# Separate scratch buffers for the rotary step: two raw tiles in the K stage, a raw and a swap tile of their own in the attention stage

## The chip, the cores and the metric

One Trainium2 chip, all 8 cores. Each core runs the same program on its own sequence of 4096 tokens (one of a batch of 8); the cores exchange nothing. The metric is the device time of the slowest core in microseconds. Each core has a matrix engine (TensorE, PE in the profile), a vector engine (VectorE, DVE), a scalar engine (ScalarE, ACT), and two engines that here only issue transfers (SyncE, SP, and GpSimd, POOL). They run beside each other and are ordered by semaphores.

## The reference

One transformer layer with attention and a mixture of experts in parallel, on `x` of shape (8, 4096, 1024):

```
xn = layernorm(x)
q, k, v = xn @ wq.T, xn @ wk.T, xn @ wv.T
q, k = rotary(q), rotary(k)               # pairs of neighbouring features
attn = softmax(q @ k.T / 32) @ v @ wo.T
ffn  = 2 shared experts(xn) + top-2 of 16 routed experts(xn)
out  = x + attn + ffn
```

The rotary step on a pair (a, b) of features is (a cos - b sin, a sin + b cos). The kernel writes it as raw * C + swap(raw) * S, where swap exchanges the two features of each pair and S carries the sign.

## The kernel before

The program is built by a planner class: each operation is appended to the list of its engine, in the order in which the Python code emits it, and each engine works through its list in that order. Dependences are written out through buffer records (`Buf`, lines 107 to 128). A record holds the writers and the readers of one generation of a buffer. `begin()` returns both lists, as the waits of the next writer, and empties them; `wrote` and `read` add to them; `rd()` returns the writers. The record goes by the name of the tile that was allocated, so two slices of one tile that are used under one name share one record.

Four stages follow each other, and each begins with a wait of every engine for everything before it (`new_phase`):

- `phase_b1`, from 0 to 468 us: layer norm of the 8 token tiles of 512, transposes, and K by features (`Kfm`). Loop `tt` runs over 9 rounds: in each, the tile `tt` is normalised and transposed while the 8 chunks `j` of K of the tile before it are projected. The last round has no tile to normalise and only projects.
- `phase_b2`, to about 768 us: V for all tokens, while GpSimd's queue converts the expert weights to bf16 in memory.
- `phase_d`, to 2592 us: attention. Loop `qt` runs over 8 query tiles of 512. Each begins with the router's logits and the projection of Q in 8 chunks `j`, then goes through 4 subtiles of 128 queries: scores, exponential, transposes of P, P times V, scaling into `Ot`, its transposes, the output projection, a copy into `att[h]` and its store to memory (`attn_sp`), for both halves `h`.
- `phase_f`, to the end: the experts and the sum.

The rotary step is `rope_step` (lines 428 to 477), used by the K and the Q projection. For a chunk whose projection (8 matmuls of 128x512) has ended in a PSUM bank it emits: `te`, a copy to `raw` on ScalarE; `tm`, a matmul of `raw` with the swap matrix on TensorE; `tv`, a copy of its result to `swp` on VectorE; `t1`, raw times cosine; `t2`, swp times sine in place; `t3`, the sum into `Kfm` or `qfm`; the last three on VectorE too. The step of chunk j is emitted after the projection of chunk j+1, so TensorE runs projection j+1 ahead of `tm` of chunk j. The cosine and sine tables of a chunk are loaded on SyncE's queue into `ct[j % 2]` and `st[j % 2]`, each load after the last reader of its buffer.

In `phase_b1` `raw` is the one tile `kraw`, `swp` is `kswp`, and t1 goes to a third tile `kt1`. In `phase_d` the tile `d_sc2` of 128x1024 serves three uses: its left half is `qraw`, its right half `qswp`, and the whole is `Ot`. All go under the name `"d_sc2"`, so `braw` and `bswp` in `rope_step` are the same record. The waits of te and t1 there are these:

```
te = P.op("S", "copy", raw[:, :], self.pb[bank][:, :],
          waits=self.pbf[bank].rd() + braw.begin(), inc="S")
...
t1 = P.op("V", "tensor_mul", dsl, raw[:, :], ctile[:, :],
          waits=braw.rd() + bct.rd() + list(dst_w), inc="V")
```

The output tiles `att[0]` and `att[1]` have their own tiles `d_at0` and `d_at1`.

Of the kernel before, what the change touches and what calls it, by code (L numbers as in the profile page):

```python
# [11 lines left out]
BF16 = mybir.dt.bfloat16  # L12
# [5 lines left out]
D = 1024  # L18
# [112 lines left out]
class Builder:  # L131
# [130 lines left out]
    def phase_b1(self):  # L262
# [8 lines left out]
                    for i in range(2)]  # L271
        xnt_b = [self.sb("b_xnt%d" % i, [128, NCH * 512], BF16)
                 for i in range(2)]
        kraw = self.sb("b_kraw", [128, 512], BF16)
        kswp = self.sb("b_kswp", [128, 512], BF16)
        kt1 = self.sb("b_kt1", [128, 512], BF16)
        ct = [self.sb("b_ct%d" % i, [128, 512], F32) for i in range(2)]
        st = [self.sb("b_stl%d" % i, [128, 512], F32) for i in range(2)]
# [60 lines left out]
        def emit_xn(tt, s4):  # L339
                p = s4 % 2  # L340
                xb, bxb = x_sub[p], self.B("b_x%d" % p)
                xn_tok, bxn = xn_tok_b[p], self.B("b_xntok%d" % p)
                bnb, nbr = self.B("b_nbr%d" % p), nbr_b[p]
                txn = P.op("V", "tensor_scalar", xn_tok[:, :], xb[:, :],
                           nbr[:, 1:2], nbr[:, 0:1], ALU.mult, ALU.add,
                           waits=bxn.begin() + self._xn_w[p], inc="V")
                bxn.wrote(self.mark("V", txn))
                bxb.read(self.mark("V", txn))
                bnb.read(self.mark("V", txn))
# [21 lines left out]
        for tt in range(self.NTT + 1):  # L371
            cur = tt if tt < self.NTT else None
            prv = tt - 1 if tt >= 1 else None
            if cur is not None:
                self._wxt[cur % 2] = self.B("b_xnt%d" % (cur % 2)).begin()
            pend = None
            tgrp = 0
            for j in range(NCH):
                if cur is not None and j % 2 == 0:
                    emit_ln(cur, j // 2)  # L380
                if prv is not None:
                    pcs = j % 2
                    xnt_p = xnt_b[prv % 2]
                    bxt_p = self.B("b_xnt%d" % (prv % 2))
                    bct, bst = self.B("b_ct%d" % pcs), self.B("b_stl%d" % pcs)
                    tc1 = self.yd(ct[pcs][:, :],
                                  self.ctab_d[prv, :, j * 512:(j + 1) * 512],
                                  waits=bct.begin())
                    bct.wrote(tc1)
                    tc2 = self.yd(st[pcs][:, :],  # L390
                                  self.stab_d[prv, :, j * 512:(j + 1) * 512],
                                  waits=bst.begin())
                    bst.wrote(tc2)
                    bank = (2, 3, 6, 7)[j % 4]
                    tproj = self.mm_group(
                        bank, self.pb[bank][:, :],
                        [(wkT[:, c * D + j * 128:c * D + j * 128 + 128],
                          xnt_p[:, c * 512:(c + 1) * 512]) for c in range(NCH)],
                        waits=bxt_p.rd() + [tok_wk])
                    bxt_p.read(self.mark("T", tproj))  # L400
                    if pend is not None:
                        self.rope_step(*pend, tbuf=(kt1, self.B("b_kt1")))
                    pend = (bank, kraw, kswp, ct[pcs], st[pcs],
                            "b_kraw", "b_kswp", "b_ct%d" % pcs,
                            "b_stl%d" % pcs, 4 + (j % 2),
                            self.Kfm, j * S + prv * 512, "Kfm")
                if cur is not None and j >= 2:
                    if j % 2 == 0:
                        emit_xn(cur, j // 2 - 1)
                    elif j == 7:  # L410
                        emit_xn(cur, 3)
                    emit_trans(cur, tgrp)
                    tgrp += 1
            if prv is not None:
                self.rope_step(*pend, tbuf=(kt1, self.B("b_kt1")))
            if cur is not None:
                while tgrp < 8:
                    emit_trans(cur, tgrp)
                    tgrp += 1
                xnt_c = xnt_b[cur % 2]  # L420
                bxt_c = self.B("b_xnt%d" % (cur % 2))
                tsp = self.ad(self.xnsp_d[cur, :, :], xnt_c[:, :],
                              waits=bxt_c.rd())
                bxt_c.read(tsp)
                self._xnsp_toks.append(tsp)
# [101 lines left out]
    def phase_d(self):  # L527
# [5 lines left out]
                for h in range(2)]  # L533
        xnt = self.sb("d_xnt", [128, NCH * 512], BF16)
        qfm = self.sb("d_qfm", [128, NCH * 512], BF16)
        qraw = None
        qswp = None
        ct = [self.sb("d_ct%d" % i, [128, 512], F32) for i in range(2)]
        st = [self.sb("d_stl%d" % i, [128, 512], F32) for i in range(2)]
        Pb = [self.sb("d_P0", [128, S], BF16)]  # L540
# [7 lines left out]
        comb = [self.sb("d_comb%d" % i, [128, NE], BF16) for i in range(2)]  # L548
        r6 = [self.sb("d_r%d" % i, [128, 1], F32) for i in range(5)]
        cbt = self.sb("d_cbt", [16, 512], BF16)  # L550
        sc2 = self.sb("d_sc2", [128, D], BF16)
        Ot = sc2
        att = [self.sb("d_at%d" % i, [128, 512], BF16) for i in range(2)]
        nmh = [self.sb("d_nmh%d" % i, [128, 1], F32) for i in range(2)]
        lpart = self.sb("d_lp", [128, 8], F32)
        lall = self.sb("d_la", [128, 1], F32)
        nmp = self.sb("d_nmp", [128, 1], F32)

        self._at_toks = []
        qraw = sc2[:, 0:512]  # L560
        qswp = sc2[:, 512:1024]
        tok_wq = self.gload([(wqT[:, :], self.wT_d["wqT"]),
                             (rws[:, :], self.rw_d)])
        tok_wo = [self.gload([(woTh[h][:, :], self.woT_d[h])])
# [31 lines left out]
        for qt in range(self.NTT):  # L596
# [25 lines left out]
            pend = None  # L622
            for j in range(NCH):
                pcs = j % 2
                bct, bst = self.B("d_ct%d" % pcs), self.B("d_stl%d" % pcs)
                tc1 = self.yd(ct[pcs][:, :],
                              self.ctab_d[qt, :, j * 512:(j + 1) * 512],
                              waits=bct.begin())
                bct.wrote(tc1)
                tc2 = self.yd(st[pcs][:, :],  # L630
                              self.stab_d[qt, :, j * 512:(j + 1) * 512],
                              waits=bst.begin())
                bst.wrote(tc2)
                bank = (6, 7, 2, 3)[j % 4]
                tproj = self.mm_group(
                    bank, self.pb[bank][:, :],
                    [(wqT[:, c * D + j * 128:c * D + j * 128 + 128],
                      xnt[:, c * 512:(c + 1) * 512]) for c in range(NCH)],
                    waits=bxt.rd() + [tok_wq])
                bxt.read(self.mark("T", tproj))  # L640
                if pend is not None:
                    qfm_w[pend[0]] = self.rope_step(*pend[1:], dst_w=wq0)
                pend = (j, bank, qraw, qswp, ct[pcs], st[pcs],
                        "d_sc2", "d_sc2", "d_ct%d" % pcs,
                        "d_stl%d" % pcs, 4 + (j % 2),
                        qfm, j * 512, "d_qfm")
            qfm_w[pend[0]] = self.rope_step(*pend[1:], dst_w=wq0)
# [7 lines left out]
            for s4 in range(4):  # L655
# [102 lines left out]
                        ptv_tok[kc_t] = self.mark("V", tptv)  # L758
                self.pbf[2].wrote(self.mark("T", tpv[0]))
                self.pbf[3].wrote(self.mark("T", tpv[1]))  # L760
                bO = self.B("d_sc2")
                wO = bO.begin()
                tevs = []
                for h in range(2):
# [21 lines left out]
                    bOT.wrote(self.mark("V", tv))  # L786
                for h in range(2):
                    pat = h
                    bat = self.B("d_at%d" % pat)
                    wat = bat.begin()  # L790
                    bank = 4 + h
                    twv = self.mm_group(
                        bank, self.pb[bank][:, :],
                        [(OT[:, c * 512 + s4 * 128:c * 512 + s4 * 128 + 128],
                          woTh[h][:, c * 512:(c + 1) * 512])
                         for c in range(NCH)],
                        waits=bOT.rd() + [tok_wo[h]])
                    bOT.read(self.mark("T", twv))
                    tve = P.op("V", "tensor_copy", att[pat][:, :],
                               self.pb[bank][:, :],  # L800
                               waits=self.pbf[bank].rd() + wat, inc="V")
                    self.bank_read(bank, self.mark("V", tve))
                    bat.wrote(self.mark("V", tve))
                    t0 = qt * 512 + s4 * 128
                    tsp = self.yd(
                        self.atsp_d[t0:t0 + 128, h * 512:h * 512 + 512],
                        att[pat][:, :], waits=bat.rd())
                    bat.read(tsp)
                    self._at_toks.append(tsp)
# [478 lines left out]
```

How the kernel before makes its waits and increments, by code:

```python
    def replay(self, eng_name, eng, sems):  # L93
        for meth, args, kw, waits, incs, drain in self.ops[eng_name]:
            if drain:
                eng.drain()
            for s, v in waits:
                eng.wait_ge(sems[s], v)
            if meth == "_wait_only":
                continue
            inst = getattr(eng, meth)(*args, **kw)
            for s, amt in incs:
                inst = inst.then_inc(sems[s], amt)
```

## Time and profile before

| | |
|---|---|
| three runs | 4399.02, 4469.96 (median), 4926.54 us |
| profiled execution, its own time | 4394.64 us |
| its span on the slowest core (core 2) | 4393.1 us |
| TensorE matmul busy | 3513.7 us (80%) |
| VectorE busy | 1473.0 us (34%) |
| ScalarE busy | 606.2 us (14%) |
| mean granted TensorE clock, core 2 | 0.901 of full speed |

Busy times are sums over the instructions of one engine, so matmuls that overlap in the pipeline count once where they overlap. An engine's idle time costs something only where the engine is on the path that sets the end; which wait ended last is read from the trace, and that is what the rows further down show. In them `d_sc` is the tile `d_sc2` (buffer numbers are left out of names), `pb` is a PSUM bank, and every instruction stands at line 101, the planner's helper.

### The profile page before, as it was taken

To read this page: it belongs to the slowest core of one execution; us is meant where nothing else is said; L and a number is where in the kernel's file an instruction comes from. 1 tells how busy PE (TensorE), PEld (TensorE's weight loads), DVE (VectorE), ACT (ScalarE), POOL (GpSimd) and SP (SyncE) were. 2 spreads that over 40 slices of the span, in tenths; PEclk is the share of its full clock that TensorE was granted. 3 is DMA by queue.
4 is the path that set the end of the run, shared out by engine and by line. 5 is a ranking of instruction groups with operands and counts; after the bars stand their busy time and mean duration, and the time that the engine had idled before them with its cause. 6 is when DMAs were issued, how large, how long until landed. Compare 5 with 4: busy or idle time off the path is not lost.

```text
span 4393.1 us, 49454 instructions; the slowest of 8 cores (4375.3 to 4393.1 us)
## 1 busy us (share of the span) xinstructions
PE 3513.7 (80%) x15904; PEld 1522.9 (35%) x15904; DVE 1473.0 (34%) x3681; ACT 606.2 (14%) x1507; POOL 23.6 (1%) x50
## 2 busy tenths in 40 slices
PE   3555453787878787878787859999999999999998
PEld 1111121333333333333333324444444444444443
DVE  3555100433433434343333423232323232323131
ACT  2222110111111111111111111010101010101010
POOL 0000000000000000000000000000000000000000
PEclk8777776988988898989898979999999999999999
DMA  4444899101010101010101045343434343434342
GB/s 121 132 135 127 150 132 135 50 7 52 6 54 5 53 6 52 7 51 8 51 7 43 6 101 192 108 174 114 175 113 173 115 171 108 178 107 177 104 170 89
DMA packets 110219, 412.59 MB, mean 94 GB/s; under 512 B 13312, under 2 KB 21760, under 8 KB 87312
## 3 DMA queue, kind: packets, MB, share of 16 engines
q1 hardware_dynamic: 105520, 359.06, 24.9%
q0 software_dynamic: 3296, 41.98, 7.2%
q10 hardware_dynamic: 1152, 8.39, 0.5%
q8 instruction: 135, 2.21, 0.2%
q14 instruction: 116, 0.95, 0.1%
HBM read 415.57 MB, written 58.85 MB: 108 GB/s over the span
## 4 chain that ended last, share of the span: by engine, by line
PE 69%; DMA 11%; DVE 9%; issue 6%; ACT 4%; DVEq 1%; SPq 0%; ACTq 0%; POOL 0%; POOLq 0%
PE pb L101 69%; DMA wdr_bf<-wdr 6%; DMA f_wd<-wdr_bf 3%; DVE d_sc L101 2%; ACT d_P L101 2%; DVE b_st L101 1%; DVE d_OT L101 1%; DVE b_kswp L101 1%; ACT d_sc L101 1%; DMA f_wgu<-wgu_bf 1%; DVE d_qfm L101 1%; DMA b_x<-x 1%; DMA d_rws<-rw 1%; DMA c_wvT<-wvT 1%; DVEq L98 1%
## 5 line engine op out<-in xcount | busy, mean ns | idle before, releaser
L101 PE MATMUL pb<-f_xnt,f_wgu 128*128 128x512 bf16 x4096 | 907.9, 380 | 28.0 <-DMA f_xnt<-xn_sp 18.8
L101 PE MATMUL pb<-Vs,d_PT 128*128 128x512 bf16 x2048 | 553.5, 408 | 91.2 <-DVE d_PT L101 91.2
L101 PEld LDWEIGHTS pb<-f_xnt,f_wgu 128*128 128x128 bf16 x4096 | 392.0, 98 | 513.8 <-issue 59.7
L101 PE MATMUL pb<-f_wd,f_h 128*128 128x512 bf16 x2048 | 461.3, 383 | 34.5 <-DMA f_wd<-wdr_bf 19.4
L101 PE MATMUL pb<-Kfm,d_qfm 128*128 128x512 bf16 x2048 | 461.3, 387 | 11.7 <-ACT d_cbt L101 11.7
L101 DVE CAST d_PT<-pb 128x128 bf16<-128x128 f32 x1024 | 289.6, 290 | 235.4 <-PE pb L101 235.4
L101 DVE SCALAR_TENSOR_TENSOR f_uu<-pb,f_cb 128x512 bf16<-128x512 f32 x256 | 176.9, 691 | 564.4 <-PE pb L101 564.4
L101 ACT ACTIVATE f_sg<-pb 128x512 bf16<-128x512 f32 x256 | 152.8, 597 | 1320.0 <-PE pb L101 1229.1
L101 PEld LDWEIGHTS pb<-f_wd,f_h 128*128 128x128 bf16 x2048 | 195.3, 98 | 300.5 <-issue 86.0
L101 PEld LDWEIGHTS pb<-Kfm,d_qfm 128*128 128x128 bf16 x2048 | 202.0, 99 | 261.7 <-issue 33.8
L101 PEld LDWEIGHTS pb<-Vs,d_PT 128*128 128x128 bf16 x2048 | 172.8, 104 | 242.2 <-issue 127.9
L101 PE MATMUL pb<-identS,d_P 128*128 128x128 bf16 x1024 | 229.9, 230 | 23.1 <-ACT d_P L101 23.1
L101 DVE TENSOR_TENSOR f_acc<-pb,f_x 128x512 f32<-128x512 f32 x64 | 43.9, 686 | 531.4 <-PE pb L101 507.3
L101 PE MATMUL pb<-c_wvT,c_xnt 128*128 128x512 bf16 x512 | 127.5, 416 | 117.8 <-DMA c_xnt<-xn_sp 90.2
L101 ACT ACTIVATE d_P<-pb,d_nmp 128x512 bf16<-128x512 f32 x256 | 172.5, 685 | 316.3 <-PE pb L101 316.3
L101 PE MATMUL pb<-d_woTh,d_OT 128*128 128x512 bf16 x512 | 180.1, 529 | 17.7 <-DVE d_OT L101 17.7
L101 PE MATMUL pb<-b_xnt,b_wkT 128*128 128x512 bf16 x512 | 166.5, 486 | 4.1 <-ACT b_xnt L101 4.1
L101 PE MATMUL pb<-identS,b_xntok 128*128 128x128 bf16 x256 | 50.3, 260 | 146.6 <-DVE b_xntok L101 116.8
L101 PEld LDWEIGHTS pb<-identS,d_P 128*128 128x128 bf16 x1024 | 106.1, 104 | 164.2 <-issue 65.8
L101 DVE TENSOR_REDUCE d_la<-d_lp 128x1 f32<-128x8 f32 x32 | 5.2, 161 | 388.8 <-ACT d_P L101 388.8
L101 PE MATMUL pb<-d_xnt,d_wqT 128*128 128x512 bf16 x512 | 134.6, 414 | 0.0
L101 PE MATMUL pb<-d_sc,pswapS 128*128 128x512 bf16 x64 | 25.8, 403 | 122.8 <-ACT d_sc L101 122.8
(89 smaller groups left out, 2315.7 us busy)
## 6 DMA issues: line engine op xcount, KB each, us to landing
f_wgu<-wgu_bf SPq DMA_DIRECT2D x126, 1024.0 KB, 4.9
f_wd<-wdr_bf SPq DMA_DIRECT2D x128, 512.0 KB, 3.4
b_x<-x SPq DMA_DIRECT2D x32, 512.0 KB, 5.3
b_ct<-ctab SPq DMA_DIRECT2D x64, 256.0 KB, 3.4
b_stl<-stab SPq DMA_DIRECT2D x64, 256.0 KB, 3.8
wgu_bf<-wgu POOLq DMA_DIRECT2D x16, 1024.0 KB, 31.6
d_ct<-ctab SPq DMA_DIRECT2D x64, 256.0 KB, 3.0
d_stl<-stab SPq DMA_DIRECT2D x64, 256.0 KB, 4.2
```

What stands on the lines that cost most here:

```text
L98: eng.wait_ge(sems[s], v)
L101: inst = getattr(eng, meth)(*args, **kw)
```

## The change

In the K stage `kraw` becomes two tiles that alternate with the chunk, each with its own record. In the attention stage `d_sc2`, `d_at0` and `d_at1` go; `Ot` becomes a tile of its own (`d_O`), and `qraw` and `qswp` become two tiles with a record each. The attention-output tiles `att[0]` and `att[1]` are now these same two tiles, under these same records. Arithmetic, loops and the order of the operations are untouched; the bytes allocated in the attention stage stay the same, and in the K stage 1 KB per partition is added.

```
-        kraw = self.sb("b_kraw", [128, 512], BF16)
+        kraw = [self.sb("b_kraw%d" % i, [128, 512], BF16) for i in range(2)]
...
-                    pend = (bank, kraw, kswp, ct[pcs], st[pcs],
-                            "b_kraw", "b_kswp", "b_ct%d" % pcs,
+                    pend = (bank, kraw[j % 2], kswp, ct[pcs], st[pcs],
+                            "b_kraw%d" % (j % 2), "b_kswp", "b_ct%d" % pcs,
...
-        sc2 = self.sb("d_sc2", [128, D], BF16)
-        Ot = sc2
-        att = [self.sb("d_at%d" % i, [128, 512], BF16) for i in range(2)]
+        Ot = self.sb("d_O", [128, D], BF16)
+        qraw = self.sb("d_qraw", [128, 512], BF16)
+        qswp = self.sb("d_qswp", [128, 512], BF16)
+        att = [qraw, qswp]
+        att_n = ["d_qraw", "d_qswp"]
...
-        qraw = sc2[:, 0:512]
-        qswp = sc2[:, 512:1024]
...
-                        "d_sc2", "d_sc2", "d_ct%d" % pcs,
+                        "d_qraw", "d_qswp", "d_ct%d" % pcs,
...
-                bO = self.B("d_sc2")
+                bO = self.B("d_O")
...
-                    bat = self.B("d_at%d" % pat)
+                    bat = self.B(att_n[pat])
```

## Rows read from the trace of the kernel before

**Rows 1.** Attention stage by windows: stretch, us, busy by engine (instructions), TensorE clock, DMA.
```profile
768.00:2592.00 1824.00, 1423.83 (x6718) 631.70 (x6716) 712.76 (x2269) 244.60 (x705) 4.16 (x8) 0.89 0.10 28
```

**Rows 2.** Waits of TensorE, attention stage: who waited for whom, us, times, longest.
```profile
PE pb L101 <- ACT d_sc L101: 122.8, 56, 3.7
```

**Rows 3.** Waits of ScalarE in the K stage.
```profile
ACT b_kraw L101 <- DVE b_kt L101: 17.7, 14, 2.8
```

**Rows 4.** Timeline, one Q step: start, us, engine, operation, out<-in, count [idle before <-releaser].
```profile
1001.80 0.38 PE L101 MATMUL pb<-d_sc,pswapS 128*128 128x512 bf16 x1 [1.96 <-ACT d_sc L101]
...
1002.02 1.89 PE L101 MATMUL pb<-d_xnt,d_wqT 128*128 128x512 bf16 x8
...
1003.22 0.69 DVE L101 TENSOR_TENSOR d_qfm<-d_sc,d_ct 128x512 bf16<-128x512 bf16 x1 [0.17 <-DVE d_sc L101]
...
1004.62 0.43 DVE L101 TENSOR_TENSOR d_qfm<-d_qfm,d_sc 128x512 bf16<-128x512 bf16 x1
...
1005.13 0.59 ACT L101 CAST d_sc<-pb 128x512 bf16<-128x512 f32 x1 [3.47 <-DVE d_qfm L101]
...
1005.86 0.38 PE L101 MATMUL pb<-d_sc,pswapS 128*128 128x512 bf16 x1 [1.96 <-ACT d_sc L101]
```

**Rows 5.** Timeline, one step of the last K tile, where only the projection runs.
```profile
450.14 0.38 PE L101 MATMUL pb<-b_kraw,pswapS 128*128 128x512 bf16 x1 [0.56 <-ACT b_kraw L101]
...
450.69 0.69 DVE L101 CAST b_kswp<-pb 128x512 bf16<-128x512 f32 x1 [0.24 <-PE pb L101]
451.30 0.68 DVE L101 TENSOR_TENSOR b_kt<-b_kraw,b_ct 128x512 bf16<-128x512 bf16 x1
451.89 0.69 DVE L101 TENSOR_TENSOR b_kswp<-b_kswp,b_stl 128x512 bf16<-128x512 bf16 x1
...
452.07 0.59 ACT L101 CAST b_kraw<-pb 128x512 bf16<-128x512 f32 x1 [2.07 <-DVE b_kt L101]
452.66 0.33 SPq L101 DMA_DIRECT2D b_stl<-stab  x1
...
452.80 0.38 PE L101 MATMUL pb<-b_kraw,pswapS 128*128 128x512 bf16 x1 [0.56 <-ACT b_kraw L101]
```

**Rows 6.** Swap matmuls: count, ns min/median/max, first to last start; Q tiles, K's last tile.
```profile
L101 PE MATMUL pb<-d_sc,pswapS x8: 376/377/582, 771.6 to 800.0; 128*128 128x512 bf16 x8
...
L101 PE MATMUL pb<-d_sc,pswapS x8: 376/377/584, 2363.1 to 2391.5; 128*128 128x512 bf16 x8
...
L101 PE MATMUL pb<-b_kraw,pswapS x8: 376/376/585, 444.8 to 464.2; 128*128 128x512 bf16 x8
```

**Rows 7.** The late sine table: timeline, its load (KB, us to landing), attention stage's sine loads.
```profile
458.16 0.69 DVE L101 TENSOR_TENSOR b_kswp<-b_kswp,b_stl 128x512 bf16<-128x512 bf16 x1 [0.78 <-DMA b_stl<-stab]
...
b_stl<-stab SPq DMA_DIRECT2D x1, 256.0 KB, 5.3
...
d_stl<-stab SPq DMA_DIRECT2D x62, 256.0 KB, 4.2
```

**Rows 8.** Chain that ended last: start, us, matmuls: scores of first and third subtile.
```profile
800.03 16.47 PE pb L101 x66
...
1350.11 14.03 PE pb L101 x65
...
2392.75 15.21 PE pb L101 x65
```

**Rows 9.** Windows: the projection of the third Q tile, and the stretch behind it.
```profile
1226.00:1254.00 28.00, 13.48 (x58) 5.11 (x56) 16.80 (x28) 3.52 (x6) 0.00 (x0) 0.96 0.42 113
1254.00:1259.00 5.00, 3.62 (x10) 1.26 (x11) 2.48 (x5) 0.84 (x2) 0.00 (x0) 0.55 0.17 46
```

**Rows 10.** Timeline: output stores and the next tile's first copy; landing, us min/median/max.
```profile
984.89 2.89 SPq L101 DMA_DIRECT2D attn_sp<-d_at  x2
...
996.27 0.59 ACT L101 CAST d_sc<-pb 128x512 bf16<-128x512 f32 x1 [8.17 <-PE pb L101]
...
DMA to landing us min/median/max: 1.7/1.7/3.6
```

More of the change, by code:

```diff
@@ L535, in phase_d @@
         qfm = self.sb("d_qfm", [128, NCH * 512], BF16)
-        qraw = None
-        qswp = None
         ct = [self.sb("d_ct%d" % i, [128, 512], F32) for i in range(2)]
```

## The prediction

> **What bounds the kernel now.** I began with the busy table and the table of stages: TensorE is the busiest engine, and in the attention stage, which fills 1824 us of the 4393.1 us span, it is busy for 1424 us [rows 1]. So the question for any edit of the rotary step is whether TensorE waits there. The list of who waited for whom, cut to that stage, answers it: TensorE stood 122.8 us, in 56 waits, for ScalarE's copy of a projected Q chunk (`d_sc` is the tile that holds `qraw`) [rows 2]. 56 is 8 query tiles times 7, every chunk of a tile but its first. I then read one such step in the timeline [rows 4], and looked for the same step without the extra wait. The kernel contains one: the last K tile, where no layer norm is left to interleave, runs the same rotary step with separate raw and swapped tiles [rows 5].
>
> **The step, name by name.** Call the operations of one rotary step te (ScalarE copies the projection out of PSUM), tm (TensorE's pair-swap matmul), tv (VectorE copies the swap out), t1, t2 (VectorE multiplies by cosine, by sine) and t3 (adds). TensorE issues projection j+1 before tm of j, so te of j+1 has its input early. In rows 4 tm starts at 1001.80, the eight projection matmuls follow at 1002.02 and take 1.89, so TensorE's work ends 2.11 after tm began; the next tm starts at 1005.86. The step lasts 4.06 and TensorE idles 1.96 of it. What ended last is te at 1005.13, and its wait names t3 (1004.62 + 0.43): raw and swap share one buffer record, so te waits for all readers and writers of both. t1 also waits for tv (its 0.17), for the same reason.
>
> **Attention stage, the term that counts.** With separate records te waits for t1 alone, and t1 for te. The new cycle is the one of rows 5: tm to tv 0.55 (450.14 to 450.69), tv to t1 0.61, t1 to te 0.77 (451.30 to 452.07), te to the next tm 0.73: 2.66. The same engines run the same tile sizes here; D's t1 is 0.69 where K's is 0.68, so 2.67. Next in line: VectorE's four operations, 0.69 + 0.68 + 0.69 [rows 5] + 0.43 [rows 4], fill 2.49 of the 2.67; t2 and t3 keep their place, now off the cycle, and TensorE's 2.11 lies under it. With t2 and t3 gone from the path, VectorE would be late next, 0.18 behind. Two results bound the mean gap. Undisturbed it is 2.67. The whole last K tile took 444.8 to 464.2 for 7 gaps, 2.77, because one sine table came 0.78 late [rows 6, 7]. I take 2.72, the middle, since D's tables land in 4.2 us and the late one of K took 5.3 [rows 7]. Before, the eight tiles needed 28.4 us six times, 28.8 and 29.0 from first to last tm: 228.2 over 56 gaps, 4.075 [rows 6]. Saving: 56 x (4.075 - 2.72) = 75.9; bounds 73.1 and 78.7. It lies on the chain: TensorE takes its instructions in order and each stage starts only when the one before has ended, so nothing else uses up the saved time.
>
> **K stage, nearly nothing.** Doubling `kraw` frees te from t1 of the previous step. ScalarE waited for that 17.7 us in 14 waits [rows 3]. Seven of them are the last tile's, 2.07 or more each [rows 5], 14.5; so at most 3.2 us are left for the seven tiles before it, once a tile, in the last chunk. What TensorE does next there are transposes of a tile that VectorE normalises behind the previous rotary step; that covers these waits, and I count them at nothing (3.2 if it did not). In the last tile VectorE becomes the pace: 2.49, about 2.53 with its wait on itself, against 2.66, so 7 x 0.13 = 0.9, if the tables keep up. Bounds: 0 and 4.1.
>
> **The parts without a price.** `Ot` gets its own tile and the two attention-output tiles move onto `qraw` and `qswp`; byte sizes stay, no instruction is added. Two waits appear. The first te of a tile now waits for the store of the last attention output, and tv for the second half's. The store is issued at 984.89, that te runs at 996.27, and stores land in 1.7, at most 3.6 [rows 10]: 11.4 us of cover by the router and two projections. Behind te nothing else is queued on ScalarE but the next te; TensorE would wait in tm. In the other direction the first output copy waits for t1 and t3 of the last chunk, which the tile's scores, softmax and second product lie behind. On SyncE's queue the table loads of chunk j+2 go out after t1 and t2 of chunk j as before, only closer together.
>
> **The clock, a small plus.** The first 65 matmuls after the projection take 126.8 us over the eight tiles, where an undisturbed run of 65 takes 14.03, 112.2 in all: 14.5 us too long [rows 8]; the granted clock is 0.96 inside the projection and falls to 0.55 in the thin stretch at its end, where only two tm and a small transpose run [rows 9]. In the last tile that stretch runs from two gaps less 2.11 before the last tm (2391.5 - 8.15 + 2.11 = 2385.5) to the first score at 2392.75, some 7.3 us; two gaps in it lose 1.35 each, about a third. I take 4 us back, an estimate between 0 and 14.5. The Trainium skill (TensorE: Matmul & The Clock Gate, Part 1) says that the throttled clock is the default and that activity releases it; by that rule the gain lies on this side of zero, and the fall to 0.55 agrees.
>
> **Sum.** 75.9 + 0.9 + 4 = 80.8 us off the profiled execution's 4394.64: 4313.8, or 1.84% less. That execution lies at the low end of the runs shown (4399.02, 4469.96, 4926.54); an execution stretched as the median one is would come to about 4388.
>
> **Rivals.**
> A, the forecast: 4307 (78.7 + 0.9 + 8) to 4322 (73.1 alone).
> B, the tables become the pace. The sine tile is reloaded into its own buffer every second step. Its load leaves 0.77 after t2's start (451.89 to 452.66); if it lands in 5.3 [rows 7], two steps need 0.77 + 5.3 + 0.1, 3.1 a step: 56 x 0.975 = 54.6 saved, 4340. A landing of 5.8, half the rise from 4.2 to 5.3 once more, gives 3.34 and 4354. For it: one load did this in K's last tile. Against: only one of them, and at 4.2 two steps need 5.07 where 5.34 are there. The Trainium skill (DMA: Bandwidth & Descriptors, Latency and other measured facts) speaks against the change here: HBM access latency rises from 0.2 to 2 us under high load. With that 1.8 on top of 4.2 two steps would need 6.87 and the time would be 4356, an estimate; the one late load agrees in direction.
> C, the clock returns all of it: 78.7 + 0.9 + 14.5 = 94.1, 4300. For it: the thin stretch shrinks. Against: two tm with 2.67 between them and 1.3 us of transposes stay.
> D, the projection falls to 1.2 GHz. At half the clock TensorE's 2.11 would be 4.22 and the pace; in half of the gaps that leaves 28 x 1.355 - 28 x 0.145 = 34, 4361. Against: 0.96 is granted with TensorE idle half the time, and the idle share falls.
> E, slower: the store on `qraw` holds the first te of every tile. Beyond a landing of 11.4 us each further microsecond costs 8, one a tile; at 21.5 the gain of 80.8 is gone, and at 32.5 the kernel is 2% slower, 4483. The longest landing is 3.6.
> F, the change does not do what it says: some other shared record keeps te behind t3, and only K's 0.9 remains, 4394. Against it the lists in the code, and rows 5, where the step with separate records shows the wait on t1.
>
> **How the numbers follow.** Chances: A 0.57, B 0.14, C 0.17, D 0.05, E 0.02, F 0.05. The time is A's, 4314. The range runs from C less the 4.4 us between the two lowest executions shown, 4296, to B's upper end, 4354; it leaves out D, E and F, 0.12, and a little of B and C. Two per cent, about what a measurement of this kernel can tell from no change, is 88 us, that is 4307. C and the lowest edge of A lie beyond it: faster 0.25. Slower is E and a like accident, 0.03. The rest, 0.72, is within.
>
> **What would show it.** Right: TensorE's waits for the Q copy fall from 122.8 to about 45 us (six times 0.56 and once 2.3 a tile), te's releaser is the cosine product instead of the final add, and first to last tm of a tile takes 18.7 to 19.4. B would show VectorE waiting for `d_stl`; C and D the length of the first 65 score matmuls and the granted clock; E a first te that waits for `attn_sp`; F a te still released by t3. K should shrink by a microsecond, the last stage not at all. I am wrong above all if the gap is not near 2.67, or if the time saved in the tiles is given back in the scores behind them.

## The result, and the profile after

| | before | after |
|---|---|---|
| median of ten executions | 4441.64 us | 4326.36 us |
| lowest | 4397.77 us | 4317.24 us |
| profiled execution, its own time | 4394.64 us | 4318.43 us |
| its span on the slowest core (core 2 in both) | 4393.1 us | 4316.8 us |
| first to last swap matmul, 8 query tiles, mean of the cores | 229.5 us | 154.2 us |
| attention stage, first router matmul to last output projection, mean of the cores | 1814.6 us | 1742.5 us |

The ratio is 0.9794, with a 95% interval of 0.9752 to 0.9836: 2.1% faster, with the 2% bound inside the interval, so whether the gain is more than 2% stays open. The medians contain executions in which one half of the chip ran at a lower clock; the ratio, and the times given for the experiments, leave them out. The forecast was 4314 us, from 4296 to 4354.

The attention stage of core 2 in one row of the windows (columns as in [rows 1]): 1747 us where it was 1824, and TensorE is busy for nearly the same time as before.

```profile
768.00:2515.00 1747.00, 1418.71 (x6699) 629.62 (x6696) 705.03 (x2267) 244.04 (x704) 2.85 (x6) 0.89 0.09 29
```

Of the 77 us that went, 72 are TensorE's idle time and 5 its busy time. The waits of the same stage of core 2 (who waited for whom, us in all, times, longest) answer to [rows 2]:

```profile
PE pb L101 <- ACT d_qraw L101: 50.3, 55, 3.9
...
PE pb L101 <- DVE d_lg L101: 33.3, 7, 4.9
...
ACT d_qraw L101 <- DVE d_qfm L101: 128.2, 55, 5.4
...
DVE d_qswp L101 <- DMA d_stl<-stab: 5.8, 6, 3.4
```

TensorE's wait for the Q copy fell from 122.8 to 50.3 us, by 72.5; the forecast had about 45. The last line is a wait that this core did not have before: VectorE waits 5.8 us for sine tables, 3.4 of them once, in the first tile. One step in the timeline of core 2, weight loads left out, answers to [rows 4]:

```profile
993.83 0.38 PE L101 MATMUL pb<-d_qraw,pswapS 128*128 128x512 bf16 x1 [0.56 <-ACT d_qraw L101]
...
994.05 1.89 PE L101 MATMUL pb<-d_xnt,d_wqT 128*128 128x512 bf16 x8
...
994.38 0.69 DVE L101 CAST d_qswp<-pb 128x512 bf16<-128x512 f32 x1 [0.24 <-PE pb L101]
...
994.99 0.68 DVE L101 TENSOR_TENSOR d_qfm<-d_qraw,d_ct 128x512 bf16<-128x512 bf16 x1
...
995.59 0.68 DVE L101 TENSOR_TENSOR d_qswp<-d_qswp,d_stl 128x512 bf16<-128x512 bf16 x1
...
995.76 0.59 ACT L101 CAST d_qraw<-pb 128x512 bf16<-128x512 f32 x1 [2.07 <-DVE d_qfm L101]
...
996.49 0.38 PE L101 MATMUL pb<-d_qraw,pswapS 128*128 128x512 bf16 x1 [0.56 <-ACT d_qraw L101]
```

From tm to tm it is 2.66, as in [rows 5]. The copy at 995.76 starts while the sine product (995.59) still runs, 0.77 after the cosine product (994.99): it waits for that one, which also writes `d_qfm`, and no longer for the final sum. TensorE idles 0.56 of the step instead of 1.96. The swap matmuls of the first and the last Q tile and the landing of the store that now reads `d_qraw` answer to [rows 6, 10]:

```profile
L101 PE MATMUL pb<-d_qraw,pswapS x8: 376/376/604, 766.6 to 789.4; 128*128 128x512 bf16 x8
...
L101 PE MATMUL pb<-d_qraw,pswapS x8: 376/377/582, 2295.8 to 2314.5; 128*128 128x512 bf16 x8
...
DMA to landing us min/median/max: 1.7/1.7/1.8
```

Tiles now take 18.6 to 19.7, and the first one 22.8, the 3.4 us of its late table more. The chain that ended last (start, us, matmuls) answers to [rows 8]:

```profile
1008.76 16.50 PE pb L101 x65
...
1105.45 14.03 PE pb L101 x65
...
2315.74 16.66 PE pb L101 x65
```

The scores of a first subtile take 15.3 to 17.1, by tile, where those of a third take 14.03. The last ones took 15.21 before and 16.66 now. Added over the eight tiles, the first ones went from 126.8 to 129.4 on this core. (The table of the experiments ends the same segment at the first transpose of P; counted so, this core has 124.7 and 127.3.) That is the part of the forecast that went the other way.

Where the 76.3 us of core 2's span went (4393.1 to 4316.8): 0.9 in the K stage, 3.4 in the V stage, 71.0 in the attention stage and 1.0 behind it. In the mean of the cores the span fell by 77.0: 0.9 ahead of the attention stage, 72.1 in it and 4.0 behind it. The change touches neither the V stage nor the last one; ahead of the attention stage single cores moved by +7.7 to -6.9, and what lies behind it takes 1804.6 to 1817.1 in the mean of the cores in the runs below, whatever the edit. So the experiments are compared by their sums inside the attention stage, and single times only beside them.

### The profile page after: what moved, and what is told of

The parts are those of the page before. It is cut to its first block, busy times and chain, and to the rows that moved or that the text cites. A ratio compares the mean times of both kernels' runs of the same rounds, so it can differ in the third digit from the quotient of the medians.

```text
span 4316.8 us, 49439 instructions; the slowest of 8 cores (4291.5 to 4316.8 us)
## 1 busy us (share of the span) xinstructions
PE 3508.5 (81%) x15904; PEld 1521.5 (35%) x15904; DVE 1466.5 (34%) x3681; ACT 605.5 (14%) x1507; POOL 23.6 (1%) x50
## 4 chain that ended last, share of the span: by engine, by line
PE 69%; DMA 13%; DVE 8%; issue 6%; ACT 3%; DVEq 0%; SPq 0%; ACTq 0%; POOLq 0%
PE pb L101 69%; DMA wdr_bf<-wdr 6%; DMA f_wd<-wdr_bf 3%; ACT d_P L101 2%; DMA d_stl<-stab 2%; DVE b_st L101 1%; DMA f_wgu<-wgu_bf 1%; DVE d_OT L101 1%; DVE b_kswp L101 1%; DVE d_O L101 1%; DVE d_qfm L101 1%; DMA b_x<-x 1%; DVE b_xntok L101 1%; DMA c_wvT<-wvT 1%; DVEq L98 0%
## 5 line engine op out<-in xcount | busy, mean ns | idle before, releaser
L101 PE MATMUL pb<-c_wvT,c_xnt 128*128 128x512 bf16 x512 | 124.7, 409 | 112.0 <-DMA c_xnt<-xn_sp 82.5
L101 PE MATMUL pb<-d_woTh,d_OT 128*128 128x512 bf16 x512 | 180.5, 529 | 17.5 <-DVE d_OT L101 17.5
L101 PE MATMUL pb<-f_xnt,f_wgs 128*128 128x512 bf16 x512 | 121.0, 379 | 0.0
```

Of the source, the lines that this page charges most:

```text
L101: inst = getattr(eng, meth)(*args, **kw)
```

## The experiments

The table gives sums over the eight query tiles, worked out from the matmul records and averaged over the 8 cores, in us. "Swaps" is first to last tm; "router" is from the first router matmul to the first Q projection; "first scores" is the score segment of the first subtile (eight undisturbed ones are 110.5); "out proj." is from the first output-projection matmul to the next scores or router. Each row is one execution; e1 to e4 ran on one chip, e5, e7, e10 and e11 on another. In the changed kernel the stage takes 1739.1 to 1746.1 by core, so a difference of 1 or 2 us between two rows says nothing.

| | swaps | router | first scores | P and P times V | out proj. | stage |
|---|---|---|---|---|---|---|
| before | 229.5 | 42.3 | 124.2 | 736.9 | 194.2 | 1814.6 |
| after | 154.2 | 42.4 | 126.8 | 737.5 | 194.6 | 1742.5 |
| e1_records | 154.2 | 42.3 | 127.5 | 735.9 | 194.0 | 1740.5 |
| e2_t1_waits | 171.7 | 42.4 | 124.1 | 734.1 | 188.7 | 1749.1 |
| e3_tables3 | 152.7 | 42.4 | 127.4 | 739.0 | 195.0 | 1743.4 |
| e4_fill | 153.0 | 42.0 | 110.5 | 738.0 | 186.4 | 1718.4 |
| e11_before_fill | 230.1 | 41.9 | 117.2 | 735.8 | 194.6 | 1807.0 |
| e5_raw2 | 129.2 | 42.4 | 124.8 | 734.9 | 193.0 | 1712.8 |
| e7_router_banks | 161.7 | 7.0 | 123.4 | 734.8 | 191.8 | 1693.6 |
| e10_all_fill | 132.9 | 6.7 | 110.5 | 733.6 | 191.6 | 1649.9 |

### e1_records: the records alone, storage and the K stage as before

The kernel before with two records over the halves of `d_sc2`, which stays one tile; `kraw` single, `d_at0` and `d_at1` kept.

```
+        self.bufs["d_qraw"] = Buf()
+        self.bufs["d_qswp"] = Buf()
...
-                        "d_sc2", "d_sc2", "d_ct%d" % pcs,
+                        "d_qraw", "d_qswp", "d_ct%d" % pcs,
...
-                bO = self.B("d_sc2")
-                wO = bO.begin()
+                bO = self.B("d_qraw")
+                bO2 = self.B("d_qswp")
+                wO = bO.begin() + bO2.begin()
...
+                    bO2.wrote(self.mark("V", tev))
...
+                    bO2.read(self.mark("T", tmm))
```

> The kernel before with two buffer records in place of one for the raw and the swap half; the storage (one tile for raw, swap and Ot, own tiles for the attention output) and the single kraw stay. Theory (the shared record was the wait): TensorE's waits for the Q copy fall from 122.8 us to 42 to 52, first to last swap matmul summed over the eight Q tiles falls from 228.2 to between 149 and 157 (changed kernel: 155.7), the K stage ends where it did before. Rival (the storage matters, or the output tiles that moved onto raw and swap cost or give something): the sum stays near 228, or the attention stage differs from the changed kernel's by more than 5 us.

The swaps take 154.2, to the tenth what they take after the full change, and the stage is 2.0 shorter, within the spread. The waits of TensorE on core 2 in this kernel:

```profile
PE pb L101 <- ACT d_sc L101: 46.0, 54, 4.3
```

All that the swaps gain comes from the bookkeeping: te was ordered behind t2 and t3, which touch other bytes of the same tile. That `att` lies on `qraw` and `qswp` in the full change costs nothing that shows. The K stage, with its single `kraw`, ends at 468.5 (mean of the cores) where it ended at 467.9 before and ends at 467.0 after the change. The execution took 4363.92 us, with cores 0 to 3 between 4303.1 and 4320.8; cores 4 and 5 took 1851.7 and 1829.7 us behind the attention stage, which the edit doesn't touch, where the others took 1800.7 to 1816.5.

### e2_t1_waits: one of the two order constraints put back

```
-                       waits=braw.rd() + bct.rd() + list(dst_w), inc="V")
+                       waits=[self.mark("V", tv)] + braw.rd() + bct.rd() +
+                             list(dst_w), inc="V")
```

> The changed kernel, but the cosine product t1 waits for the swap copy tv again, as it did under the shared record; te still waits for t1 alone. Theory (the gap is the cycle tm, tv, t1, te): tv to t1 goes from 0.61 back to 0.86, the gap from 2.66 to 2.91, so the sum over the eight Q tiles is 56 x 2.91 = 163 plus late tables (0 to 6): 163 to 169 against 155.7. Rival (only te's release from t3 counts, the rest is hidden): the sum stays at 153 to 158.

The timeline of core 6, the slowest here, weight loads left out:

```profile
1001.33 0.38 PE L101 MATMUL pb<-d_qraw,pswapS 128*128 128x512 bf16 x1 [0.89 <-ACT d_qraw L101]
...
1001.88 0.69 DVE L101 CAST d_qswp<-pb 128x512 bf16<-128x512 f32 x1 [0.24 <-PE pb L101]
...
1002.81 0.69 DVE L101 TENSOR_TENSOR d_qfm<-d_qraw,d_ct 128x512 bf16<-128x512 bf16 x1 [0.24 <-DVE d_qswp L101]
...
1003.59 0.59 ACT L101 CAST d_qraw<-pb 128x512 bf16<-128x512 f32 x1 [2.41 <-DVE d_qfm L101]
...
1004.32 0.38 PE L101 MATMUL pb<-d_qraw,pswapS 128*128 128x512 bf16 x1 [0.89 <-ACT d_qraw L101]
```

tv to t1 is 0.93 (1001.88 to 1002.81) instead of 0.61, and the step 2.99 instead of 2.66: what is added on the cycle comes out at the cycle, so te to tm to tv to t1 is the right loop. The 171.7 lies above the 163 to 169 expected, since tv to t1 had taken 0.86 in the kernel before and takes 0.93 here; why wasn't settled. But of the 17.5 us that the swaps lost, the stage lost only 6.6, and the time was 4335.6 us. First scores, P and the output projections took 2.7, 3.4 and 5.9 less. In this execution the slower projection gave part of its loss back behind itself, as the faster one had lost part of its gain.

### e3_tables3: a third pair of tables

`ct` and `st` with three buffers each; room for them comes from halving `OT`, which then alternates between two records with the subtile.

```
-        ct = [self.sb("d_ct%d" % i, [128, 512], F32) for i in range(2)]
-        st = [self.sb("d_stl%d" % i, [128, 512], F32) for i in range(2)]
+        ct = [self.sb("d_ct%d" % i, [128, 512], F32) for i in range(3)]
+        st = [self.sb("d_stl%d" % i, [128, 512], F32) for i in range(3)]
...
-        OT = self.sb("d_OT", [128, NCH * 512], BF16)
+        OT = self.sb("d_OT", [128, NCH * 256], BF16)
+        for i in range(2):
+            self.bufs["d_OT%d" % i] = Buf()
...
-                pcs = j % 2
+                pcs = j % 3
...
```

> The changed kernel with three cosine and three sine tiles in the attention stage instead of two (room for them comes from keeping the transposed attention output for two subtiles instead of four). Each load leaves one step earlier. Theory (what the gap has above 2.66 is late tables): VectorE's waits for d_stl (5.8 us in 6) go to below 1, and the sum over the eight Q tiles falls from 155.7 to 149 to 151. Rival (the tables are limited by how fast they can be moved, not by when they are asked for): waits of 3 us or more remain and the sum stays above 153.

VectorE's waits for tables on core 2:

```profile
DVE d_qswp L101 <- DMA d_stl<-stab: 3.2, 1, 3.2
```

The scattered late tables go; one long wait a core stays, 1.6 to 4.5 us, 3.1 in the mean where the changed kernel had 4.3 in all. The swaps gain 1.5, to 152.7 on this core too, between what the theory (149 to 151) and the rival (above 153) had, and the stage gains nothing. Tables are a term of some microseconds here, not the pace. Why one table is late even so wasn't settled. The lowest time was 4326.51 us.

### e4_fill: useless matmuls in TensorE's last idle gap

Before the last rotary step of each Q tile, one group of 8 matmuls of 128x512 goes into PSUM bank 6; nobody reads its result.

```
+            tdm = self.mm_group(
+                6, self.pb[6][:, :],
+                [(wqT[:, c * D:c * D + 128], xnt[:, c * 512:(c + 1) * 512])
+                 for c in range(NCH)])
+            bxt.read(self.mark("T", tdm))
```

> The changed kernel with eight matmuls more per Q tile (one projection group again, its result unused) between the last two swap matmuls, where TensorE idles 2.28 us. They take 1.9 us at full clock. Theory (the thin stretch at the end of the projection is what lowers the clock under the first scores): the first 65 score matmuls of the eight tiles fall from 129.4 us towards 112.2, to 112 to 120, and the attention stage is 6 to 17 us shorter. Rival (the clock falls whatever stands there): they stay at 125 to 131 and the stage is as long as before or up to 4 us longer.

Three windows of core 2 of the changed kernel (us, busy by engine, granted clock, DMA share, GB/s): the end of the second tile's projection with its last swap, the start of the scores, and the scores behind it.

```profile
1002.00:1008.00 6.00, 3.00 (x12) 1.02 (x12) 5.06 (x9) 1.19 (x3) 0.00 (x0) 0.91 0.62 174
1008.00:1012.00 4.00, 3.51 (x10) 1.24 (x10) 2.31 (x4) 0.26 (x1) 0.00 (x0) 0.50 0.34 77
1012.00:1022.00 10.00, 10.00 (x43) 4.31 (x42) 0.00 (x0) 2.79 (x8) 0.00 (x0) 0.91 0.19 79
```

The same place in e4_fill, core 2:

```profile
995.00:1001.00 6.00, 4.51 (x19) 1.72 (x19) 5.21 (x10) 1.40 (x3) 0.00 (x0) 1.00 0.54 178
1001.00:1005.00 4.00, 3.51 (x18) 1.63 (x18) 2.33 (x5) 0.26 (x1) 0.00 (x0) 1.00 0.26 61
1005.00:1015.00 10.00, 9.95 (x47) 4.56 (x47) 0.00 (x0) 2.79 (x8) 0.00 (x0) 1.00 0.21 84
```

With 4.51 of 6 us busy instead of 3.00, the clock stays at 1.00 (2.4 GHz), where it fell to 0.50 (1.2 GHz), and in the same 3.51 us of busy time 18 matmuls run instead of 10. The first scores take 110.5, the undisturbed value, on every core: 16.3 less, and the output projections 8.2 less. The stage is 24.1 shorter than after the change, where the theory expected 6 to 17. The time is 4308.86 us, and the span only 12 shorter in the mean of the cores, since what lies behind the stage took 1814.4 in this execution and 1804.6 in the other. The output projections ran at a mean granted clock of 0.67 instead of 0.64 (all cores); why wasn't settled. One of them in the changed kernel (core 2, columns as above):

```profile
1099.81:1104.76 4.95, 4.95 (x17) 1.85 (x17) 0.69 (x1) 0.00 (x0) 0.00 (x0) 0.72 0.00 0
```

In every run of the table their mean is 0.64 to 0.67. Their matmuls fill 180 us of the changed kernel's stage, so the missing 0.36 is some 65 us, an estimate, and far more than the first scores lost; no run here tries to get it back. The Trainium skill (TensorE: Matmul & The Clock Gate, HAM oscillation) tells of bursts of matmuls that start throttled because the engine stood idle ahead of each one, and names as remedies a loop order that keeps it busy, or padding of the short side; the two sets of windows agree that work ahead of the burst keeps the clock up (1.00 instead of 0.50).

### e11_before_fill: the same matmuls in the kernel before

The edit of e4_fill in the kernel before the change.

> The kernel before with the eight unused matmuls per Q tile between the last two swap matmuls. Theory (the thin stretch at the end of the projection lowered the clock in the kernel before as well, and the change left that as it was): scores of the first subtiles fall from 124.2 us (mean of the cores) to 110.5 to 114, the attention stage from 1813 to 1780 to 1800. Rival (the shorter gaps of the changed kernel are needed for it): they stay above 120.

The first scores fall from 124.2 to 117.2, by core 115.0 to 120.1, and the stage from 1814.6 to 1807.0, where the theory had 1780 to 1800; the execution took 4399.04 us, with the kernel before at 4393.18 to 4404.21 beside it. The scores lie between what the two sides expected. On core 2 the scores start at a clock of 1.00 in five of the eight tiles and near 0.50 in three; on core 4 they start at or near 1.00 in two of eight. The filler covers the last gap alone; with the old step TensorE idles 1.96 of 4.06 in every gap ahead of it too. That these gaps are why the clock still falls was not tried by itself. The same edit is worth 24.1 after the change and 7.6 before it, so the two help each other.

### e5_raw2: a second raw tile for Q

Odd chunks use the left half of `Ot`, which is free during the projection, under its record `d_O`.

```
-                pend = (j, bank, qraw, qswp, ct[pcs], st[pcs],
-                        "d_qraw", "d_qswp", "d_ct%d" % pcs,
+                pend = (j, bank, (qraw, Ot[:, 0:512])[j % 2], qswp,
+                        ct[pcs], st[pcs],
+                        ("d_qraw", "d_O")[j % 2], "d_qswp",
+                        "d_ct%d" % pcs,
```

> The changed kernel with a second raw tile for the odd chunks of Q (the first half of Ot, idle during the projection), as the K stage already has it; two cosine and two sine tiles as before. Theory (the gap is the cycle through t1 of the step before, so a second raw tile opens it): VectorE is the pace, and TensorE runs ahead by up to two steps, as in the changed kernel's last K tile, where first to last swap took 445.9 to 461.1, 15.3 us against 18.6. Sum over the eight Q tiles 122 to 132 instead of 155.7, attention stage 20 to 35 us shorter than the changed kernel's 1741, the clock giving or taking up to 10 of it. Rival (the tables, two steps of 2.53 for a landing of 4.2 and more, become the pace): VectorE waits 10 us or more for d_stl and the sum stays above 140. Rival (the time comes back at the scores, which need the last chunk's t3): TensorE waits for d_qfm and the stage is within 8 us of 1741.

Waits on core 2, TensorE's and then VectorE's:

```profile
PE pb L101 <- ACT d_O L101: 24.1, 16, 3.5
...
PE pb L101 <- ACT d_qraw L101: 9.3, 9, 2.3
...
DVE d_qswp L101 <- DMA d_stl<-stab: 10.9, 10, 2.7
```

The median gap is 1.94, down from 2.66, the sum 129.2 and the stage 29.7 shorter, with 4296.81 us. With the loop over te and t1 open as well, TensorE's wait for the copies falls to 33.4 on this core, and the tables come next: VectorE waits 4.4 to 14.8 us for them, by core, where it waited 3.0 to 5.8.

### e7_router_banks: four PSUM banks for the router

The wait for `d_lg` in the list of waits is the next in size that TensorE has ahead of the projection.

```
-                rb = s4 % 2
+                rb = s4
```

> The changed kernel with the router's four logit groups in four PSUM banks instead of two, so that the third need not wait for VectorE, which is busy with the routing of the subtile before (4.7 us a tile, 33.6 us in 8 waits). Not part of the change; it measures the next wait in line and the clock at the head of the projection. Theory (idle TensorE lowers the clock for what follows): the wait goes and the stage is shorter by more than the 33.6, by 36 to 50. Rival (the wait only moves, to the first swap copy on VectorE): the stage is less than 15 us shorter.

The changed kernel and then e7_router_banks, TensorE's timeline on core 2 from the router to the first two projections:

```profile
983.26 0.58 PE L101 MATMUL pb<-d_rws,d_xnt 128*128 128x16 bf16 x16 [4.74 <-DVE d_lg L101]
983.69 4.98 PE L101 MATMUL pb<-d_xnt,d_wqT 128*128 128x512 bf16 x16
```

```profile
977.61 0.95 PE L101 MATMUL pb<-d_rws,d_xnt 128*128 128x16 bf16 x32 [0.60 <-ACT d_cbt L101]
978.63 3.40 PE L101 MATMUL pb<-d_xnt,d_wqT 128*128 128x512 bf16 x15
```

The wait of 4.74 goes; the router's part falls from 42.4 to 7.0, 35.4 less. Behind it the projections start at full clock, as the windows of just these matmuls show (core 2, the changed kernel, then e7_router_banks):

```profile
983.69:988.67 4.98, 4.98 (x23) 1.99 (x21) 0.35 (x2) 0.59 (x1) 0.00 (x0) 0.72 0.01 5
```

```profile
978.63:982.03 3.40, 3.40 (x16) 1.46 (x15) 2.25 (x11) 0.58 (x1) 0.00 (x0) 1.00 0.74 216
```

So 15 recorded matmuls take 3.40, where 16 took 4.98, and the rest of the projection segment, mostly ahead of the first swap, falls from 48.7 to 36.6 over the eight tiles. The swaps lose 7.5: VectorE now waits 3.1 to 14.5 us for tables, by core, where it waited 3.0 to 5.8. The stage is 48.9 shorter; the time was 4277.48 us.

### e10_all_fill: all four together

The changed kernel with the edits of e3, e4, e5 and e7.

> The changed kernel with all of it: second raw tile, three cosine and sine tiles, four router banks and the eight unused matmuls. Theory (each takes away another wait or clock loss): attention stage 1741 less 24 (fill) less 20 to 35 (raw tile) less 33 to 45 (router), 1640 to 1665, and 4215 to 4245 us in all, 0.955 to 0.966 of the kernel before. Rival (they overlap: the clock regained by one is regained by the other, or VectorE becomes the pace): stage 1680 to 1710, 0.97.

The stage takes 1649.9, 92.6 less than after the change; the four edits alone add up to 101.8, so they overlap a little. Its two lowest executions took 4232.94 and 4237.56 us; the four lowest of the kernel before on the same chip took 4393.18 to 4404.21. Their means stand at 0.963, without an interval.

## Why the prediction was right, and where it was not

**The loop and its length: right.** te, tm, tv, t1 were named as the new cycle, 2.66 from [rows 5]; the median gap is 2.66 on every core, te follows the cosine product, and TensorE idles 0.56 a step, as forecast. e2_t1_waits lengthens this loop at one of its edges and the gap follows. The 2.11 for TensorE's own work was too high: where nothing holds it, it needs 1.94 a step (e5_raw2). It lay under the loop either way.

**The tables' share: about right.** The forecast took 2.72 as the mean gap, that is 152.3 for 56; it is 154.2 (2.75) in the mean of the cores and 155.8 on core 2, where one table came 3.4 late. The saving was put at 75.9 between 73.1 and 78.7: 75.3 in the mean, and 72.4 on core 2, just below the bounds. Tables became no pace (rival B): with only the third pair added, 1.5 is left to gain. The list of DMA issues on the page of the changed kernel (KB, median us to landing) has the sine loads a little quicker than the 4.2 of [rows 7], though they follow each other more closely:

```profile
d_stl<-stab SPq DMA_DIRECT2D x64, 256.0 KB, 3.7
```

The Trainium skill (DMA: Bandwidth & Descriptors, Latency and other measured facts) has the latency rise under high load; at this load the trace doesn't show it, and the 4356 that the prediction had for it didn't come. (By rival B's own sum, 6.87 for two steps saves 35.8 and gives 4359.)

**The K stage: the mechanism right, the size not resolved.** 0.9 was forecast; core 2 has 468.00 to 467.08, the mean of the cores 467.9 to 467.0. But other runs with the single tile end K at 468.5 (e1_records) and 467.0 (e11_before_fill), so one execution can't tell 0.9 us. The last K tile of core 2 does show VectorE as the pace, at 2.53, as worked out:

```profile
456.09 0.38 PE L101 MATMUL pb<-b_kraw,pswapS 128*128 128x512 bf16 x1 [0.36 <-ACT b_kraw L101]
...
458.62 0.38 PE L101 MATMUL pb<-b_kraw,pswapS 128*128 128x512 bf16 x1 [0.42 <-ACT b_kraw L101]
...
461.14 0.59 PE L101 MATMUL pb<-b_kraw,pswapS 128*128 128x512 bf16 x1 [2.15 <-ACT b_kraw L101]
```

**The parts without a price: right.** The store from `qraw` lands in 1.7 to 1.8, far inside its cover of 11.4, so rival E fell (its price was 7 and not 8 for each microsecond: the first tile has no store ahead of it); e1_records, with the old tiles for `att`, is no faster in the swaps.

**The clock: the term with the wrong sign.** The forecast reckoned that a shorter thin stretch at the end of the projection would return 4 us of the 14.5 that the first scores lose, and put all of it (rival C) at 0.17. The stretch got shorter, but the loss stayed: the first scores went from 124.2 to 126.8, and with P and the output projections the stage kept 72.1 of the 75.3 that the swaps gained. What failed is the step from the length of the thin stretch to the loss. It read the second window of [rows 9] as the thin stretch alone, but that window, 1254 to 1259, reaches 2.8 us into the scores, which begin at 1256.17. On core 2, which set the time, the ledger against the forecast's 80.8 reads: the projection 72.4 instead of 75.9, K 0.9 as forecast, the clock and the rest of the stage 1.4 lost instead of 4 won, and 4.4 won in stages that the change does not touch; 76.3 in all, the miss of 4.6 between 4313.8 and 4318.43. That the total came so close is in part luck: what the untouched stages gave made up for most of what the clock term missed by, 5.4. The mean granted clock of the eight tiles of core 2, in stretches counted from the first score matmul, shows where the fall lies:

| | 6 us ahead | 0 to 3 us | 3 to 6 us | 6 to 10 us |
|---|---|---|---|---|
| before | 0.66 | 0.54 | 0.86 | 1.00 |
| after | 0.89 | 0.51 | 0.78 | 1.00 |
| e2_t1_waits | 0.93 | 0.53 | 0.90 | 1.00 |
| e4_fill | 1.00 | 1.00 | 1.00 | 1.00 |

Core 2 of the kernel before, the second tile, whose scores begin at 1027.77 (to be read beside the windows at e4_fill):

```profile
1021.00:1027.00 6.00, 0.88 (x2) 0.20 (x2) 2.93 (x6) 1.17 (x2) 0.00 (x0) 0.67 0.31 89
1027.00:1031.00 4.00, 3.51 (x10) 1.25 (x10) 2.41 (x4) 0.26 (x1) 0.00 (x0) 0.50 0.27 80
1031.00:1041.00 10.00, 10.00 (x42) 4.26 (x41) 0.00 (x0) 2.79 (x8) 0.00 (x0) 0.89 0.19 77
```

Before, the clock of core 2 fell 2.7 to 5.0 us ahead of the first score, in the thin stretch, where TensorE had little to do, and came back 2.4 to 5.5 us into the scores. After, most of the stretch runs at a high clock; the fall comes 0.2 to 2.4 us ahead of the first score and ends 2.6 to 5.5 us into the scores. So the fall came later and the scores still bore it: a busier stretch ahead of them did not carry its clock over. In e2_t1_waits, with its gap of 3.00, the clock is back sooner again (0.90 from 3 to 6 us), and the first scores are 2.7 shorter; that accounts for a part of what it got back, and the rest stays open. That the idle time ahead of the scores is the cause in the changed kernel is shown by e4_fill, which fills the last gap and nothing else; in the kernel before the same filler leaves some of the falls (e11_before_fill). It also shows that C's 14.5 was there to be had, by filling the gap and not by shortening it.

**D and F** fell: the eight matmuls of a projection take 1.89 in the step shown above, as before, and te isn't released by the final sum.

## What to carry to other kernels

A record that covers a whole tile orders all operations on its halves; look for a wait whose named releaser reads or writes other bytes than the waiter, and price the loop that is left from a place where the same operations already run without it. When a wait ahead of dense matmuls is shortened but not removed, don't count on the clock: read the granted clock on both sides of the gap, and see whether a group of spare matmuls in the gap is the cheaper cure. After each wait is gone, take the next of the list: here the second raw tile (29.7 us) and two more PSUM banks for the router (48.9 us) were each worth a good part of the change itself.

## What was not expected of the hardware

Work added to the busiest engine made its stage shorter. The 64 matmuls that e4_fill adds shorten the first scores by 16.3 us, because the granted clock at their start goes from 0.50 to 1.00 while nothing else changes there. The stage is 24.1 us shorter; the output projections' 8.2 in it are not explained. The same shows without a filler in e7_router_banks: with the wait of 4.74 gone, 16 projection matmuls behind it need some 3.6 us (15 recorded ones took 3.40) instead of 4.98, at a granted clock of 1.00 instead of 0.72, so that wait cost more than its own length. And a wait of VectorE on its own earlier operation isn't free: with t1 ordered behind tv, 0.24 of idle time stands in front of it and tv to t1 takes 0.93 instead of 0.61; in the kernel before, with the same order, it was 0.17 and 0.86.
